# Routed experts kept in SBUF, the shared expert's second half ahead of the slots, and gathers that leave out rows without a pair

## What was changed

All 16 experts get a place in SBUF, over buffers that are free by then, and are loaded once, in groups; TensorE reads the place of a slot's expert into a register and multiplies from there. Steps 4 to 7 of the shared expert run ahead of the slots, and the second layer's modulation and four of the eight folds behind them. A slot's row without a pair gets a token number past the end, and the gather leaves it out. The pairs are added two tiles at a time. The diff, cut to its core:

```diff
-MOD_BANK = (0, 1, 2, 3, 6, 7, 0, 1, 0, 1, 0, 1)
+MOD_BANK = (0, 1, 2, 3, 6, 7, 0, 1, 4, 5, 0, 1)
+NO_TOKEN = 4 * T
+SOON = 5
+WRAP = 6
+EXPERT_LOADS = ((0,), (1, 2), (3, 4), (5, 6), (7, 8), (9, 10), (11, 12, 13, 14, 15))
+def place_of(e):
+    return e + WRAP if e < SOON else e - SOON if e < SOON + WRAP else e
-FOLD_AT = tuple(range(4, 4 + 3 * H1, 3))
+FOLD_AT = (10, 14, 18, 22)
...
+        w_expert = sb("w_expert", [P, E, W_ALL], FP, slots_room)
+        wmod_late = sb("wmod_late", [P, MOD_CH - 2, KC, D], FP, bridge_room)
-        w_slot = sb("w_slot", [P, RING, W_ALL])
...  sync
-            def load_slot(s):
-                r = s % RING
-                if s >= RING:
-                    sp.wait_ge(slot_down, s - RING + 1)
-                e = sp.value_load(expert_of[0:1, s:s + 1], min_val=0, max_val=E - 1)
-                sp.dma_start(w_slot[:, r], d["experts"][e]).then_inc(slot_w_in[r], 16)
+            def load_expert(e):
+                sp.dma_start(w_expert[:, place_of(e)], d["experts"][e]).then_inc(expert_in[load_of(e)], 16)
+            sp.wait_ge(proj_done, NT)
+            for e in range(3):
+                load_expert(e)
+            for q in range(6, HEAD_Q):
+                load(q)
...
+            for e in range(3, SOON):
+                sp.wait_ge(up_lo, HEAD_Q - SOON + e + 1)
+                sp.wait_ge(down_lo, HEAD_Q - SOON + e + 1)
+                load_expert(e)
+            sp.wait_ge(up_done, HEAD_Q)
+            sp.wait_ge(tabled, 1)
+            for e in range(SOON, SOON + WRAP):
+                sp.wait_ge(slot_turned, max(1, e - SOON))
+                load_expert(e)
+            sp.wait_ge(down_done, HEAD_Q)
+            for e in range(SOON + WRAP, E):
+                sp.wait_ge(slot_turned, max(1, e - SOON))
+                load_expert(e)
...  gpsimd
                 g.indirect_dma_start(out=x_slot[r], out_offset=None, in_=d["h_rows"][:, :],
-                                     in_offset=bass.IndirectOffsetOnAxis(ap=slot_tok[:, s:s + 1], axis=0)
+                                     in_offset=bass.IndirectOffsetOnAxis(ap=slot_tok[:, s:s + 1], axis=0),
+                                     bounds_check=T - 1, oob_is_err=False
                                      ).then_inc(slot_x_in[r], 16)
...  tensor
             down(3)
-            pe.wait_ge(inner_done, SHARED)
-            pe.wait_ge(silu_c_done, 2)
-            modulation(MOD_CH)
-            modulation(MOD_CH + 1)
...
+            up(5)
             pe.wait_ge(hot_done, 1)
             for c in range(2 * NT):
                 ins = t_.matmul(ps[:, 2, 0:2 * SLOTS], hot_row[:, c, :], hot_slot[:, c, 0:2 * SLOTS],
                                 start=c == 0, stop=c == 2 * NT - 1)
             ins.then_inc(tabled, 1)
+            down(4)
+            up(6)
+            down(5)
+            up(7)
+            down(6)
...
             def slot_up_rows(s):
                 pe.wait_ge(slot_xT, s + 1)
-                pe.wait_ge(slot_w_in[s % RING], 16 * (s // RING + 1))
+                if s < E:
+                    pe.wait_ge(expert_in[load_of(s)], 16 * len(EXPERT_LOADS[load_of(s)]))
+                at = pe.value_load(place[0:1, s:s + 1], min_val=0, max_val=E - 1)
+                places.append(at)
                 if s >= 2:
                     pe.wait_ge(slot_actT_done, s - 1)
                 for k in range(KC):
                     ins = t_.matmul(ps[:, 2 + s % 2, 0:2 * P], xT_slot[s % 2][:, k * P:(k + 1) * P],
-                                    w_slot[:, s % RING, k * 2 * P:(k + 1) * 2 * P], start=k == 0, stop=k == KC - 1)
+                                    w_expert[:, at, k * 2 * P:(k + 1) * 2 * P], start=k == 0, stop=k == KC - 1)
...
             slot_down_rows(SLOTS - 1)
             pe.wait_ge(slot_xT, SLOTS)
-            up(4)
-            up(5)
+            pe.wait_ge(silu_c_done, 2)
+            modulation(MOD_CH)
+            modulation(MOD_CH + 1)
...
+            fold(4)
+            fold(5)
```

More of the change, by code:

```diff
@@ L50, with load_of @@
 RING = 3
+NO_TOKEN = 4 * T
+SOON = 5
+WRAP = 6
+EXPERT_LOADS = ((0,), (1, 2), (3, 4), (5, 6), (7, 8), (9, 10), (11, 12, 13, 14, 15))
+def load_of(e):
+    return next(i for i, group in enumerate(EXPERT_LOADS) if e in group)
+def place_of(e):
+    return e + WRAP if e < SOON else e - SOON if e < SOON + WRAP else e
 def is_gate(at):
@@ L200, in build @@
         gw_parts = sb("gw_parts", [P, KC, 2 * E], FR)
+        slots_room = ExitStack()
+        w_expert = sb("w_expert", [P, E, W_ALL], FP, slots_room)
+        slots_room.close()
+        bridge_room = ExitStack()
+        wmod_late = sb("wmod_late", [P, MOD_CH - 2, KC, D], FP, bridge_room)
+        bridge_room.close()
+        act_hi = sb("act_hi", [P, KC, T], FR)
+        act_lo = sb("act_lo", [P, KC, T], FR)
         early = ExitStack()
@@ L224, in build @@
         early.close()
-        w_slot = sb("w_slot", [P, RING, W_ALL])
[L228 to L232, removed]
+        scratch = sb("scratch", [P, 2, HALF])
+        pair_row = sb("pair_row", [P, TH, 2, D])
+        pair_end = sb("pair_end", [P, D])
         w_in = sb("w_in", [P, 2, W_ALL])
@@ L240, in build @@
         inner_lo = sb("inner_lo", [P, 2, HALF], FR)
-        scratch = sb("scratch", [P, 2, HALF])
+        slot_silu = sb("slot_silu", [P, 2, P])
+        slot_act = sb("slot_act", [P, 2, P])
+        slot_actT = sb("slot_actT", [P, 2, P])
         fold_in = sb("fold_in", [P, 2, D + P])
@@ L267, in build @@
         expert_f = sb("expert_f", [P, SLOTS])
-        expert_of = sb("expert_of", [P, SLOTS], I32)
+        past = sb("past", [P, 2, SLOTS])
+        place = sb("place", [P, SLOTS], I32)
         slot_tok = sb("slot_tok", [P, SLOTS], U32)
         slot_w = sb("slot_w", [P, SLOTS])
-        head_sum = w_slot[:].rearrange("p r w -> p (r w)")[:, 0:TH * D].rearrange("p (t d) -> p t d", d=D)
+        head_sum = wmod[:, 0]
         heads_out = xn[:, 2:4, :]
         sums = h32[:, 1].rearrange("p k s -> p (k s)").rearrange("p (r q) -> p r q", r=2)
-        sign = h32[0:B, 1].rearrange("b k s -> b (k s)")[:, 0:D]
+        signs = (h32[0:B, 1].rearrange("b k s -> b (k s)")[:, 0:D], inner[0:B, 0])
         h_t = h32[:].rearrange("p a k s -> p (a k s)").rearrange("p (t k s) -> p t k s", t=TH, k=KC)
-        hot_row = xn[:].rearrange("p t d -> p (t d)").rearrange("p (c q) -> p c q", q=P)
+        hot_row = wmod[:].rearrange("p a k d -> p (a k d)")[:, 0:2 * NT * P].rearrange("p (c q) -> p c q", q=P)
         hot_slot = scratch[:].rearrange("p a t -> p (a t)").rearrange("p (c q) -> p c q", c=2 * NT)
[L282 to L289, removed]
+        slot_le = folded[:].rearrange("p r d -> p (r d)")[:, 0:SLOTS * E].rearrange("p (s e) -> p s e", e=E)
+        logitsT = scratch[0:2 * E].rearrange("p a t -> p (a t)")
+        h_rows4 = h32[:].rearrange("p a k s -> p (a k s)").rearrange("p (r d) -> p r d", d=D)
+        x_slot = [h_rows4[:, i] for i in range(3)]
+        xT_slot = [h_row[:, i] for i in range(2)]
+        row_bufs = [h_row[:, 0], h_row[:, 1], folded[:, 0], folded[:, 1]]
+        o_slot = [xn[:, i] for i in range(RING)]
+        pair_rows = [(pair_row[:, i, 0], pair_row[:, i, 1]) for i in range(TH)]
         ps = ctx.enter_context(nc.psum_tensor("ps", [P, 8, 512], FP))
@@ L302, in build @@
         down_arrived = [sem(f"down_arrived{r}") for r in range(2)]
-        row_saved = [sem(f"row_saved{r}") for r in range(2)]
-        slot_w_in = [sem(f"slot_w_in{r}") for r in range(RING)]
+        row_saved = [sem(f"row_saved{r}") for r in range(TH)]
+        expert_in = [sem(f"expert_in{i}") for i in range(len(EXPERT_LOADS))]
         slot_x_in = [sem(f"slot_x_in{r}") for r in range(3)]
@@ L441, in wmod_loads, with wmod_of, mod_row_of @@
             return at // 2 + 1 + (H1 // 2 if at >= MOD_CH else 0)
+        def wmod_of(at):
+            return wmod[:, at % 2] if at < MOD_CH + 2 else wmod_late[:, at - MOD_CH - 2]
+        def mod_row_of(at):
+            return mod_row[:, at % 2] if at < MOD_CH + 4 else scratch[:, at % 2]
         def after_down(engine, q):
@@ L536, in _ @@
             load_gate(1)
-            for q in range(2, 6):
+            load(2)
+            load(3)
+            for q in range(4, 6):
                 load(q)
-            for at in range(MOD_CH + 2, MOD_CH + 4):
-                sp.wait_ge(mod_mm, at - 1)
-                load_mod(at)
[L542 to L546, removed]
-                load_mod(at)
[L548 to L558, removed]
+            sp.wait_ge(proj_done, NT)
[3 more added lines that the diff above has]
+                load(q)
+            for h in range(2):
+                load_fold(h)
+            for e in range(3, SOON):
[11 more added lines that the diff above has]
+                load_expert(e)
+            for at in range(MOD_CH, MOD_CH + 2):
+                load_mod(at)
+            for h in range(2, 4):
+                load_fold(h)
+            sp.wait_ge(slot_down, 4 + E)
+            load(HEAD_Q)
+            load(HEAD_Q + 1)
```

(228 more changed lines are left out.)

75 lines of the change are left out of this document (30 added, 45 removed).

## What the kernel has to compute

```python
def _moe_forward(x, gate_w, w_gate_up, w_down, shared_w_gate_up, shared_w_down):
    gu_s = x2 @ shared_w_gate_up.T
    g_s, u_s = jnp.split(gu_s, 2, axis=-1)
    shared_out = jax.nn.silu(g_s) * u_s @ shared_w_down.T
    probs = jax.nn.softmax(x2 @ gate_w.T, axis=-1)
    topk_vals, topk_idx = jax.lax.top_k(probs, TOP_K)
    topk_vals = topk_vals / jnp.sum(topk_vals, axis=-1, keepdims=True)
    combine = jnp.sum(jax.nn.one_hot(topk_idx, NUM_EXPERTS) * topk_vals[..., None], axis=1)
    gu = jnp.einsum('th,eih->eti', x2, w_gate_up)
    g, u = jnp.split(gu, 2, axis=-1)
    out_e = jnp.einsum('eti,ehi->eth', jax.nn.silu(g) * u, w_down)
    return (jnp.einsum('eth,te->th', out_e, combine) + shared_out).reshape(orig_shape)
...
    mod = (_silu(L0_c) @ L0_wmod).reshape(4, 6, 1, -1)          # sa, ca, ga, sb, cb, gb
    h = _layernorm(x) * (1 + ca) + sa;  x = x + ga * _L0_attn_ref(h, ...)
    h = _layernorm(x) * (1 + cb) + sb;  x = x + gb * _L0_ffn_ref(h, ...)
    mod = (_silu(L1_c) @ L1_wmod).reshape(4, 6, 1, -1)
    h = _layernorm(x) * (1 + ca) + sa;  x = x + ga * _L1_attn_ref(h, ...)   # 8 heads q, M, z
    h = _layernorm(x) * (1 + cb) + sb;  x = x + gb * _L1_ffn_ref(h, ...)
```

## Baseline

| what | before |
|---|---|
| median of three runs | 893.85 us |
| the profiled execution's own time | 899.51 us |
| its span in the profile | 897.8 us |
| TensorE (PE) busy | 774.0 us, 86% |
| VectorE (DVE), ScalarE (ACT), GpSimd (POOL) busy | 422.5, 391.3, 374.6 us |
| DMA moved | 118.61 MB |
| experts' weights: 31 loads of 768 KB, issue to landing | 6.5 us (median) |
| DMA, 400 to 440 us | 275 GB/s, engines 78% busy |
| chain that ended last: PE, DVE, ACT, issue | 66%, 12%, 7%, 7% |

### One profiled run, no edit

How to read it: one execution, slowest core, us unless ns; L and a number is a source line. 1 busy time by engine, 2 the same in 40 slices (tenths; PEclk the granted TensorE clock), 3 DMA queues, 4 the chain that set the end, 5 groups by cost and what they waited for, 6 DMA issues and landing times.

```text
span 897.8 us, 12400 instructions
## 1 busy us (share of the span) xinstructions
PE 774.0 (86%) x4378; PEld 586.1 (65%) x4378; DVE 422.5 (47%) x804; ACT 391.3 (44%) x996; POOL 374.6 (42%) x293
## 2 busy tenths in 40 slices
PE   4797999998898988587777886699999999999997
PEld 2465868676576754455554554577888777887885
DVE  2428676767667462411111117678797552114112
ACT  3356797979913431232323322244445324333231
POOL 2423332414304621321212028737767666666562
PEclk9968999999999997998989998799999999999999
DMA  8233030304213344477778875123223222333321
GB/s 360 94 135 119 1 119 2 119 1 146 91 45 121 106 169 171 165 250 274 261 250 309 291 249 153 48 70 119 71 77 104 74 87 70 106 106 118 105 83 47
DMA packets 37405, 118.61 MB, mean 132 GB/s; under 512 B 5264, under 2 KB 6288, under 8 KB 33632
## 3 DMA queue, kind: packets, MB, share of 16 engines
q1 hardware_dynamic: 26816, 93.17, 30.0%
q0 software_dynamic: 3760, 12.32, 4.4%
q10 hardware_dynamic: 6768, 12.32, 3.7%
HBM read 101.25 MB, written 16.55 MB: 131 GB/s over the span
## 4 chain that ended last, share of the span: by engine, by line
PE 66%; DVE 12%; issue 7%; ACT 7%; POOL 5%; DMA 2%; ACTq 1%; SPq 0%; POOLq 0%; DVEq 0%
PE ps L1634 12%; PE ps L1635 11%; PE ps L1636 11%; PE ps L2037 7%; PE ps L2049 3%; PE ps L1765 3%; ACT probs L913 3%; PE ps L1643 2%; PE ps L1750 2%; PE ps L1785 2%; PE ps L1718 2%; POOL wmod L738 2%; PE ps L1753 2%; POOL w_lo L640 1%; DVE x L1314 1%
## 5 line engine op out<-in xcount | busy, mean ns | idle before, releaser
L1634 PE MATMUL ps<-act_hi,w_hi 128*128 128x512 f32 x304 | 125.3, 412 | 13.5 <-POOL w_lo L640 6.5
L1635 PE MATMUL ps<-act_lo,w_hi 128*128 128x512 f32 x304 | 122.8, 404 | 0.0
L1636 PE MATMUL ps<-act_hi,w_lo 128*128 128x512 f32 x304 | 122.6, 403 | 0.0
L913 ACT ACTIVATE probs<-ps,less_max 128x128 f32<-128x128 f32 (+1 forms) x256 | 105.5, 452 | 19.8 <-DVE less_max L1244 19.3
L640 POOL TENSOR_TENSOR w_lo<-w_in,w_hi 128x1024 fp32r<-128x1024 f32 (+1 forms) x46 | 96.7, 2102 | 34.0 <-ACT w_hi L795 34.0
L2037 PE MATMUL ps<-w_slot,wmod 128*128 128x256 f32 x248 | 68.8, 426 | 38.6 <-issue 33.3
L681 POOL TENSOR_TENSOR inner_lo<-inner,inner_hi 128x512 fp32r<-128x512 f32 x46 | 60.3, 1311 | 97.9 <-ACT inner_hi L1013 97.8
L1013 ACT ACTIVATE inner_hi<-inner 128x512 fp32r<-128x512 f32 x46 | 28.9, 629 | 145.2 <-PE ps L1636 82.3
L1244 DVE TENSOR_REDUCE less_max<-ps 128x2 f32<-128x512 f32 (+1 forms) x96 | 61.9, 686 | 62.5 <-PE ps L1753 62.5
L719 POOL DMA_INDIRECT wmod<-h_rows,slot_tok x31 | 30.2, 973 | 140.8 <-PE ps L2028 116.3
L2037 PEld LDWEIGHTS ps<-w_slot,wmod 128*128 128x128 f32 x248 | 50.3, 212 | 54.1 <-issue 39.8
(11 more groups left out here) (204 smaller groups left out, 1522.8 us busy)
## 6 DMA issues: line engine op xcount, KB each, us to landing
w_slot<-in_experts SPq DMA_DIRECT2D x31, 768.0 KB, 6.5
wmod<-in_wmod SPq DMA_DIRECT2D x12, 1024.0 KB, 4.8
w_in<-in_dense SPq DMA_DIRECT2D x22, 512.0 KB, 3.6
wmod<-in_heads_wo SPq DMA_DIRECT2D x8, 1024.0 KB, 4.9
slot_rows<-wmod ACTq DMA_DIRECT2D x31, 256.0 KB, 4.3
w_in<-in_dense SPq DMA_DIRECT2D x22, 256.0 KB, 2.6
w_in<-in_shared SPq DMA_DIRECT2D x8, 512.0 KB, 5.8
gates<-gates_d SPq DMA_DIRECT2D x4, 1024.0 KB, 4.8
```

The costliest lines, as they stand in the source:

```text
L913: ins = a_.activation(probs[:, slot, cols], ps[:, slot, cols], ACT.Exp, bias=less_max[:, slot, p:p + 1], accum_out=prob_sums[:, sum_of(u % ...
L1634: t_.matmul(out, w[0], xs[0], start=first, stop=False)
L1635: t_.matmul(out, w[0], xs[1], start=False, stop=False)
L1636: return t_.matmul(out, w[1], xs[0], start=False, stop=last)
```

## Expected

The prediction took the slots' weights, fetched anew into a ring of three, to bound the slot stretch. Its terms, -38 + 10 - 16 = -44 us, gave about 850 us, stated as 848 us, range 824 to 876 us.

## Timing with the edit

Change in run time: -7.4%.

The changed kernel takes 828.78 us (median of 4 runs, 828.02 to 833.87) against 896.2 us of the kernel before (median of 4 runs, 891.44 to 898.82): a ratio of 0.9265, 95% interval 0.9206 to 0.9324. It is faster by 67 us; forecast were 848 us, with 824 to 876 us as the range.

A forecast was written before the change was run, and what follows sets the result against it.

The forecast's parts named there:

- Main cause: Slot stretch: 31 slots each fetch their expert anew into a ring of three; resident experts give 127 us instead of 165.
- 4.1 us a slot: Slots with experts resident: 5.2 - 1.3 = 3.9 us without idle, taken as 4.1 because TensorE reads the place itself.
- the sum: Whole kernel: -38 + 10 - 16 = -44 us, about 850 us; the -38 includes four folds leaving the slot stretch.
- Reading the place on TensorE: In the slots: TensorE reads the place itself before each slot, included in the 4.1 us a slot.
- the strongest way to a slower kernel: Slots: place read stalls each 1.5 us or more, 38 us ahead half hidden: about 903 us; slower by over 1%: 0.06.
- The shared expert's second half ahead of the slots: Ahead of the slots: four steps, about 38 us of TensorE, fill routing and modulation time; slots start perhaps 10 us later.
- From the last slot to the first head product: Behind the slots: modulation and folds beside the chain of saving, gathers and layer norm; 40 us, 16 us less.
- A step that was missing: From the first head product to the end: the forecast's sum held no term for this stretch.
- Empty gather rows count as nothing: Gathers of the slots: skipping empty rows counted as nothing, since the gathers run ahead.
- All four terms: Forecast: slots -38 us, start of slots +10 us, behind the slots -16 us; no term for heads and dense layer.

## Review

### Why the prediction was right, and where its sizes were off

**Main cause: right, and larger than said.** The forecast held that the 31 slots (blocks of 128 gathered token rows, each multiplied by one expert's weights) wait for weights fetched anew, and that resident experts, kept in SBUF once loaded, take away 38 us of the slot stretch. The stretch fell by 49.5 us, from 164.8 to 115.3 us. That the reload is what was paid for is shown from both sides: with only the reloads taken out of the kernel before (its later slots then multiply by weights that are not theirs), it took 843.85 us instead of 894.99 us, and its slots 110.9 us; with the reloads put back into the changed kernel it took 867.7 us instead of 828.78 us, and its slots 148.0 us. Residency is worth 39 us in the changed kernel, 33 us of them in the slots: about half of its gain or a little more.

**The term that was mis-sized: 4.1 us a slot.** It came out at 3.72 us (115.3 / 31). The forecast took an average slot of before without its idle (3.9 us) and added 0.2 us for reading the place on TensorE. That average held two things that went. One is the folds, small products that prepare the heads' weights: the sum says that it takes four of them out of the stretch, but 4.1 us a slot still has all of them in. In the groups by line of the kernel before, 400 to 520 us, seven folds (14 products) stand in 23 slots:

```profile
L2057 PE MATMUL ps<-fold_in 128*128 128x512 f32 x14 | 7.2, 594 | 0.0
```

At 0.86 us each they are 0.26 us a slot; four in 31 slots are 0.11 us. The other, larger part is the clock. The average held slow products: the granted clock was 0.92 in the slots of before, and 1.00 in those of the changed kernel, where the eight products of a slot's up part took 1.99 us; after a wait of 6.40 us in the kernel with reloads put back they took 3.75 us. With only the reloads taken out of the kernel before, at a clock of 0.98, a slot without folds took 3.36 us (104.0 / 31, worked out below), where the forecast's 3.9 us less the folds are 3.64 us: about 0.3 us a slot, as an estimate. So the waits cost twice, in idle time and in the clock behind it. The Trainium skill describes the like on its page "TensorE: Matmul & The Clock Gate" (section "HAM oscillation — how this bites in real kernels"): a kernel that waits for DMA after each step has its clock throttled in the wait and starts the next step at the lower clock, and the advice is to order the loop so that the engine stays at the full clock. The traces here agree on the whole stretch, with 0.92 against 1.00, but not for every wait: in the kernel before, a slot's products ran slow after 2.86 us of idle and fast after 3.72 us (timeline of TensorE, start us, us, instruction, count, idle before it):

```profile
405.46 3.75 PE L2037 MATMUL ps<-w_slot,wmod 128*128 128x256 f32 x8 [2.86 <-issue]
...
423.64 1.97 PE L2037 MATMUL ps<-w_slot,wmod 128*128 128x256 f32 x8 [3.72 <-issue]
```

**Reading the place on TensorE did not cost 1.5 us a slot.** The forecast named this as the strongest way to a slower kernel: the read of a slot's place into a register would stall each slot. Without folds, the slots of the changed kernel took 111.9 us (115.3 - 4 x 0.86); those of the kernel before without reloads, which read no place, 104.0 us (110.9 - 8 x 0.86). That puts the read, with all else that differs between them, at 0.25 us a slot, near the 0.2 us that were forecast; the profile of the changed kernel shows 2.8 us of idle ahead of 12 slots' products that no other engine's work explains, 0.2 us a slot.

**The shared expert's second half ahead of the slots: right.** The slots were to start 10 us later; they started 7.2 us later (359.9 to 367.1 us). The moved products were priced at 38 us; with 5.5 us for an up part (320.44 to 325.97 us in the changed kernel) and 2.7 us for a down part they come to about 33 us, as an estimate. TensorE's busy time ahead of the slots grew by 11.2 us (312.2 to 323.4 us) and its idle time fell by 4.0 us (47.7 to 43.7 us), so most of the moved products took the place of the modulation that went behind the slots, and few filled idle time. From the last slot to the first head product 40 us were forecast for 55.7 us, and 35.9 us were measured. What bounds it is the chain that was named: saving the slots' output, gathering each token's two rows of it, adding and normalising.

**A step that was missing: the second layer's heads and dense layer.** The forecast gave nothing for the time from the first head product to the end; it fell by 9.4 us, from 317.5 to 308.0 us. 2.7 us are the last down part of the shared expert, 12 products that stood between the heads (585.59 to 588.33 us). About 5 us come from products with the activations streaming, which start closer together (told below); why they do stays open, and the rest was not traced.

**Empty gather rows count as nothing: right for the kernel as changed, not by itself.** With all rows gathered the changed kernel took 828.51 us, no different from 828.78 us. In the kernel before, the same edit alone gave 11.8 us (883.21 against 894.99 us), as gathers and reloads slow each other: expert loads landed in 5.4 instead of 6.5 us when rows were left out, and the slots' gathers in 4.0 instead of 6.8 us when the reloads were taken out. Part by part, on top of each other: rows left out -11.8 us, order and layout -15.5 us (883.21 to 867.7), residency -38.9 us. Of the last, 4.6 us may belong to order instead of residency, a wait for late modulation weights that stood only in the kernel with the reloads put back, and so may 3.6 us in its heads that were not traced. In another order the parts share the sum differently: reloads taken out of the kernel before gave 51 us at once.

Against the spans of the two profiled executions (897.8 and 826.3 us) the forecast was short by 11.5 us in the slots, 3.8 us behind them, 2.8 us ahead of them and 9.4 us in the missing term, 27.5 us in all. Against the medians it was 19 us: the spans lie 4 us above the 893.85 us from which it counted and 2.5 us below 828.78 us, and it had put its sum of 850 us down as 848 us. All four terms were short the same way, so the result lies 5 us above the lower end of the range.

### What to carry to other kernels

Where an engine stands idle ahead of each of many equal steps for something that is loaded more than once, look first whether it can stay; free the room by moving the work that holds it, and price the move by the idle time that it fills and the work that makes way for it. Price a removed wait with the time of undisturbed steps, not with the mean of all steps less their idle time. The worth of a part that saves traffic depends on what else moves: test it in the kernel where it will stand.

### What the runs showed that was not expected

Products that stream the activations start closer together in the changed kernel, at the same granted clock of 1.00 in both stretches shown. The timelines of TensorE in the dense layer, the kernel before first, with the first and the fourteenth product of an up part:

```profile
792.69 0.40 PE L1634 MATMUL ps<-act_hi,w_hi 128*128 128x512 f32 x1
...
795.73 0.40 PE L1635 MATMUL ps<-act_lo,w_hi 128*128 128x512 f32 x1
```

and the changed kernel, the first and the twelfth:

```profile
723.10 0.39 PE L1708 MATMUL ps<-act_hi,w_hi 128*128 128x512 f32 x1
...
725.59 0.39 PE L1710 MATMUL ps<-act_hi,w_lo 128*128 128x512 f32 x1
```

That is 0.234 us each (3.04 / 13) before and 0.226 us (2.49 / 11) after; over the 720 such products of heads and dense layer (22 x 24 + 16 x 12) about 5 us. Their mean time is 0.396 us in the kernel before and in both kernels built on it, and 0.389 us in the changed kernel and both kernels built on it, reloads or not. So it goes with what these share; the place of the buffers in SBUF is one such thing, but which of them it is was not tried, and the cause stays open.

Leaving rows out did not make a gather quicker to issue. One took 967 ns on GpSimd in the slots of before, and 1,022 ns in those of the changed kernel, whether rows were left out (8.40 MB in the queue of the gathers) or all were gathered (12.32 MB). In the kernel before with rows left out it took 1,037 ns. All three with the longer issue pass a bounds check to the gather and the kernel before does not; the check was not tried by itself.
